# A recommender tower on one core: an eleventh table by one-hot matmuls in two of eight units, and another order of steps at the end of the last

## The chip, the core and the metric

The kernel runs on one core of a Trainium2 chip. The metric is the device time in microseconds (us) of one execution; the time of the kernel before is the median of three runs. The engines are called as in the profile: PE (matrix products; PEld is its loading of weights), DVE (vector), ACT (scalar), POOL (here it issues the gathers) and SP (issues transfers). A "q" behind a name (SPq) is the engine's queue that issues transfers.

## The reference

For each of 2048 samples one row of 128 numbers is read from each of 26 tables. With the sample's dense row these are 27 vectors; all 351 products of two different vectors, followed by the dense row, go through a tower of three layers.

```python
e = jnp.stack([tbl_0[ids[:, 0]], ..., tbl_25[ids[:, 25]]], axis=1)     # 2048 x 26 x 128
combined = jnp.concatenate([e, r_dense_x[:, None, :]], axis=1)         # 2048 x 27 x 128
interact = jnp.einsum('bfd,bgd->bfg', combined, combined)
z = interact[:, _TRIU_I, _TRIU_J]                                      # 2048 x 351
h = jnp.concatenate([z, r_dense_x], axis=1)
h = jnp.maximum(h @ W_top1 + b_top1, 0.0)                              # 479 -> 512
h = jnp.maximum(h @ W_top2 + b_top2, 0.0)                              # 512 -> 256
y = h @ W_top3                                                         # 256 -> 1
```

Ten tables have 1000 rows, eight 1250, seven 12500 and one 125000.

## The kernel before

The samples are worked off in 8 units (0 to 7) of 256. In a unit a feature (a table's 256 rows) comes into `feat` in one of two ways.

**Gathered tables (16).** POOL issues one indirect transfer for each table and each half (128 samples) of a unit: 32 for a unit, 256 in all, in one loop over units, halves and tables, into `emb`. PE transposes them into PSUM by matmuls with the identity (L491), four tables at a time: a *row bank*, `("rows", w)`. A unit has row banks 0 to 3 (first half of its samples) and 4 to 7 (second half). ACT copies each bank from PSUM to `feat` (L665). POOL may overwrite a part of `emb` once the row bank of the unit before that read it is transposed.

**Held tables (10, those of 1000 rows).** They lie in SBUF for the whole run, each split into a high and a low part of fewer bits. For a unit SP loads the ids of its samples onto every partition (`ids_row`), DVE compares them with row numbers (L778) and so makes one-hot pieces of 4 chunks x 256 samples, two for a table, into a ring of four buffers; PE multiplies the table's chunks with them (L514 high, L515 low), 16 matmuls for a table. The table's number in the unit is `("held", o)`.

When all features of a unit are there, PE makes the products in eight *product batches* `("gram", b)` of 32 samples (L531): batches 0 to 3 need the first half's row banks, 4 to 7 the second half's, and both need every held table. ACT copies each batch to SBUF (L678). SP writes the products to DRAM and reads them back so that pairs lie on partitions (`z_raw`); ACT and DVE split them into `z_h` and `z_l` (L687, L808). The tower of a unit (`l1`, `l2`, `l3`, L549 to L598) runs one unit later, between the next unit's steps. After unit 7 follow the towers of units 6 and 7, that of 7 after its products have been through DRAM: the tail.

Nothing schedules at run time: `steps(i)` writes out the order of a unit's steps, and PE, ACT and DVE each walk through that list (`plan[i]`) and do their part of each step. `whole` units (1 to 6) have the tower of the unit before in them. `"parts"` is the split of the dense features for the tower (ACT L672, DVE L786). `"next hot"` is the first two tables' one-hot pieces of the next unit.

An eleventh held table is already provided for, the last gathered one, of 1250 rows and so of 10 chunks (pieces of 4, 4 and 2). It is the *extra table*, `EXTRA` = 10, and is used in the units of `EXTRA_UNITS`, which is empty before. In such a unit the last table of row banks 3 and 7 is not gathered (`bank_count`).

Of the kernel before, what the change touches and what calls it, by code (L numbers as in the profile page):

```python
# [30 lines left out]
def dlrm_tower_kernel(nc, x_t, ids_g, ids_h, gathered, held, often, w1, b1, w2, b2, w3, out):  # L31
# [28 lines left out]
    HALF = BATCHES // UNIT  # L60
# [17 lines left out]
    NB = len(BANKS)  # L78
    RING = 3
    GRING = 2  # L80
    HOTS = 4
    OFTEN = EXTRA_UNITS

# [4 lines left out]
    def is_last(j):  # L88
        return j == UNITS - 1

    def merged(*spans):
        at = [(start + (end - start) * (n + 0.5) / len(steps), m, n, step)
              for m, (steps, start, end) in enumerate(spans) for n, step in enumerate(steps)]
        return [step for *_, step in sorted(at)]
# [3 lines left out]
    def tables_of(i):  # L98
        return list(range(NH)) + ([EXTRA] if i in OFTEN else [])
# [9 lines left out]
    def hot_steps(o):  # L109
        return [("hot", (o, q)) for q in range(len(pieces_of(o)))]  # L110

    def steps(i):
        later, last = i > 0, is_last(i)
        rows = [("rows", w) for w in range(UNIT * NB)]
        tables = tables_of(i)
        gram = [("gram", b) for b in range(BATCHES)]
        z = [("z", c) for c in range(ZC)] if later else []
        whole = later and not last
        l1 = [("l1", n) for n in range(N1)] if whole else []
        l2 = [("l2", n) for n in range(N2)] + [("weigh", 0)] if whole else []  # L120
        l3 = [("l3", 0)] if whole else []
        following = [("next hot", (o, q)) for o in range(2) for q in range(PIECES)]
        end = tables[-1]

        after = {o: [] for o in tables}
        for w in range(NB):
            after[2 * w] += [rows[w]]
        after[5] += [("dense", 0)]
        after[6] += z[:1]
        after[7] += z[1:]  # L130
        if i == 0:
            after[NH - 2] += [("weights", 0)]
        if whole:
            after[end - 1] += l1[:1] + following[:1] + rows[NB:NB + 1]
            after[end] += l1[1:2] + following[1:2] + rows[NB + 1:NB + 2] + l1[2:] + rows[NB + 2:NB + 3]
        else:
            after[end] += following[:2] + rows[NB:NB + 3]
        found = []
        for o in tables:
            found += [("held", o)]  # L140
            if o + 2 <= end:
                found += hot_steps(o + 2)
            found += after[o]
        rest = following[2:]
        if whole:
            return found + gram[:HALF] + [("parts", 0)] + rows[-1:] + rest + l2 + gram[HALF:] + l3
        found += gram[:HALF - 1] + rows[-1:] + rest + gram[HALF - 1:HALF]
        return found + ([("weights low", 0)] if i == 0 else []) + [("parts", 0)] + gram[HALF:]

    plan = [steps(i) for i in range(UNITS)]  # L150


# [30 lines left out]
    with ctx:  # L183
        placed_at = {}

        def sb(name, shape, dt):
            placed_at[name] = -(-nc.sbuf_base // 32) * 32
            return ctx.enter_context(nc.sbuf_tensor(name, shape, dt))
# [4 lines left out]
        gram = sb("gram", [ROWS_UP, PAIR, F, GROUPS], fp32)  # L193
# [679 lines left out]

SAMPLES = 256
HELD = 10
EXTRA_UNITS = ()


# [46 lines left out]
```

## Time and profile before

| | |
|---|---|
| median of three runs | 360.93 us (360.52 to 361.26) |
| the profiled execution | 359.84 us, its span 358.0 us |
| PE busy | 323.2 us, 90% of the span |
| POOL busy | 246.0 us, 69% |
| DVE busy | 250.2 us, 70% |
| ACT busy | 154.7 us, 43% |
| granted PE clock, mean | 0.995 of full |

The span goes from the first to the last instruction; the execution's own time is 1.84 us more. PE's ends are modelled: a matmul is shown as 0.28 us long while the next starts 0.12 us after it, so for PE the distance of starts is what counts. POOL's 0.30 us between two gathers counts as idle.

### The profile page before, as it was taken

What the parts mean: (1) busy time and instruction counts of PE and PEld (TensorE: products, weight loads), DVE (VectorE), ACT (ScalarE), POOL (GpSimd) and SP (SyncE); (2) the same over time, 40 slices, a digit from 0 to 9 for tenths busy, and PEclk for the clock granted to TensorE, in tenths of its full rate; (3) what the DMA queues carried; (4) which work ended last, traced back from release to release, by engine and by line L of the source; (5) the groups of instructions that cost most, each with busy time, mean ns of one, the idle gap of its engine ahead of it and who ended that gap; (6) DMA issues with size and microseconds to landing.
All of it is one profiled execution on the core that took longest, in us unless ns stands there. A gap on an engine that the chain in (4) does not pass through costs nothing.

```text
span 358.0 us, 9806 instructions
## 1 busy us (share of the span) xinstructions
PE 323.2 (90%) x4178; PEld 310.1 (87%) x4178; DVE 250.2 (70%) x299; ACT 154.7 (43%) x282; POOL 246.0 (69%) x263
## 2 busy tenths in 40 slices
PE   0687799997999999999999999998999989978996
PEld 0677689996999989998999999998999989977984
DVE  4999969963599548965599648965499546950334
ACT  3597652434323552335323453335334453343422
POOL 5777777777777777777777777777777777774000
PEclk9999999999999999999999999999999999998999
DMA  7999425622356225552346225551356325311310
GB/s 207 373 334 276 109 74 160 195 81 60 92 141 190 72 68 143 116 181 55 97 136 190 76 70 144 130 165 54 84 149 184 82 70 143 97 53 38 89 42 1
DMA packets 32522, 44.93 MB, mean 125 GB/s; under 512 B 18935, under 2 KB 20607, under 8 KB 32478
## 3 DMA queue, kind: packets, MB, share of 16 engines
q1 hardware_dynamic: 23368, 25.95, 25.3%
q0 software_dynamic: 8192, 16.79, 16.9%
q10 hardware_dynamic: 918, 1.56, 1.4%
q8 instruction: 33, 0.54, 0.6%
q14 instruction: 11, 0.09, 0.1%
HBM read 38.07 MB, written 6.20 MB: 124 GB/s over the span
## 4 chain that ended last, share of the span: by engine, by line
POOL 42%; PE 31%; issue 15%; DMA 8%; DVE 2%; ACT 1%; SPq 1%; POOLq 0%; ACTq 0%; DVEq 0%
POOL emb L465 42%; PE ps_feat L514 8%; PE ps_feat L515 7%; PE ps_gram L531 6%; DMA emb<-in_tbl,idx 4%; PE ps_mix L583 3%; PE ps_feat L491 3%; DMA products_dram<-gram 2%; DVE hot L778 1%; PE ps_mix L588 1%; DMA late_z_raw<-products_dram 1%; DMA idx<-in_ids 1%; PE ps_mix L598 1%; PE ps_mix L549 1%; SPq L379 1%
## 5 line engine op out<-in xcount | busy, mean ns | idle before, releaser
L465 POOL DMA_INDIRECT emb<-in_tbl,idx x256 | 245.3, 958 | 80.4 <-issue 75.9
L778 DVE TENSOR_TENSOR hot<-ids_row,ps_rows 128x1024 fp32r<-128x1024 int32 x160 | 184.9, 1212 | 10.4 <-PE ps_feat L515 6.6
L514 PE MATMUL ps_feat<-hot,held_h 128*128 128x256 f32 x640 | 161.7, 292 | 14.9 <-DVE held_l L756 10.3
L515 PE MATMUL ps_feat<-hot,held_l 128*128 128x256 f32 x640 | 157.0, 284 | 0.0
L514 PEld LDWEIGHTS ps_feat<-hot,held_h 128*128 128x128 f32 x640 | 123.2, 193 | 19.1 <-issue 15.6
L515 PEld LDWEIGHTS ps_feat<-hot,held_l 128*128 128x128 f32 x640 | 123.6, 193 | 0.0
L665 ACT COPY feat<-ps_feat 128x512 f32<-128x512 f32 x104 | 63.7, 619 | 108.5 <-PE ps_feat L491 58.8
L531 PEld LDWEIGHTS ps_gram<-feat 128*56 128x56 f32 x2048 | 56.4, 135 | 2.6 <-issue 1.5
L531 PE MATMUL ps_gram<-feat 128*56 128x56 f32 x2048 | 58.6, 219 | 0.0
L491 PE MATMUL ps_feat<-ident,emb 128*128 128x128 f32 x256 | 38.4, 274 | 14.2 <-DMA emb<-in_tbl,idx 14.1
L491 PEld LDWEIGHTS ps_feat<-ident,emb 128*128 128x128 f32 x256 | 28.9, 140 | 16.3 <-issue 14.2
L678 ACT COPY gram<-ps_gram 120x432 f32<-120x432 f32 x64 | 33.3, 520 | 20.6 <-PE ps_gram L531 19.4
L816 DVE TENSOR_SCALAR h_x<-ps_mix,b_sb 128x256 f32<-128x256 f32 x28 | 13.5, 482 | 26.4 <-PE ps_mix L549 26.4
L690 ACT ACTIVATE h_h<-ps_mix,b_sb 128x256 fp32r<-128x256 f32 x28 | 13.3, 474 | 42.3 <-DVE h_x L816 42.3
L549 PE MATMUL ps_mix<-z_h,w1z_h 117*128 117x256 f32 x84 | 24.3, 289 | 1.9 <-DVE z_l L808 1.7
L549 PE MATMUL ps_mix<-z_h,w1z_l 117*128 117x256 f32 x84 | 23.6, 280 | 0.0
L549 PE MATMUL ps_mix<-z_l,w1z_h 117*128 117x256 f32 x84 | 23.5, 280 | 0.0
L786 DVE TENSOR_TENSOR den_l<-dense,den_h 128x256 fp32r<-128x256 f32 x7 | 4.4, 628 | 23.9 <-ACT den_h L672 23.9
L549 PEld LDWEIGHTS ps_mix<-z_h,w1z_h 117*128 117x128 f32 x84 | 15.8, 189 | 3.1 <-DVE z_l L808 3.1
L549 PEld LDWEIGHTS ps_mix<-z_l,w1z_h 117*128 117x128 f32 x84 | 15.9, 189 | 0.0
L549 PEld LDWEIGHTS ps_mix<-z_h,w1z_l 117*128 117x128 f32 x84 | 15.8, 188 | 0.0
L801 DVE TENSOR_TENSOR h_l<-h_x,h_h 128x256 fp32r<-128x256 f32 x32 | 13.4, 419 | 1.8 <-ACT h_h L690 1.7
(107 smaller groups left out, 254.6 us busy)
## 6 DMA issues: line engine op xcount, KB each, us to landing
ids_row<-in_ids_h SPq DMA_DIRECT2D x40, 256.0 KB, 4.3
products_dram<-gram SPq DMA_DIRECT2D x30, 189.0 KB
emb<-in_tbl,idx POOLq DMA_INDIRECT x256, 2.5
held_raw<-in_held SPq DMA_DIRECT2D x8, 512.0 KB, 11.8
z_raw<-products_dram SPq DMA_DIRECT2D x84, 26.0 KB
held_raw<-in_held ACTq DMA_DIRECT2D x2, 512.0 KB, 4.6
dense<-in_dense_t SPq DMA_DIRECT2D x8, 128.0 KB, 2.1
w1z_raw<-in_W_top SPq DMA_DIRECT2D x3, 234.0 KB
```

What stands on the lines that cost most here:

```text
L465: pool.indirect_dma_start(emb[:, h, f, :], None, table, bass.IndirectOffsetOnAxis(ap=idx[:, i * UNIT + h, f:f + 1].bitcast(u32), axis=0),) ...
L491: ins = nc.tensor.transpose(ps_feat[:, slot_of(i, ("rows", k)), f * TILE:(f + 1) * TILE], emb[:, h, first + f, :], ident[:])
L514: nc.tensor.matmul(dst, high[:, first + c, :], moving, start=q == 0 and c == 0, stop=False)
L515: ins = nc.tensor.matmul(dst, low[:, first + c, :], moving, start=False, stop=ends)
L531: ins = nc.tensor.matmul(ps_gram[side * SIDE:side * SIDE + M, nth % GRING, g * M:(g + 1) * M], two, two, start=True, stop=True)
L549: ins = nc.tensor.matmul(bank_of(j, "l1", k), *term, start=c == 0 and m == 0, stop=c == ZC and m == 2)
L665: nc.scalar.copy(feat[:, b, f], src).then_inc(act_out, 1)
L678: nc.scalar.copy(*products_copy(i, b)).then_inc(gram_act, 1)
L690: nc.scalar.activation(h1_h[:, k, :], bank_of(j, kind, k), ACT.Relu, bias=b1_sb[:, k:k + 1]).then_inc(h1_high, 1)
L778: nc.vector.tensor_tensor(hot[:, n % HOTS, 0:count, :], bass.AP(ids_row, o * UC, [[SLOTS * UC, HR], [0, count], [1, UC]]), row_nums[:, num ...
L801: nc.vector.tensor_tensor(h1_l[:, k, :], h1_x[:, k % 2, :], h1_h[:, k, :].bitcast(fp32), ALU.subtract).then_inc(h1_low, 1)
L816: nc.vector.tensor_scalar(h1_x[:, k % 2, :], bank_of(j, kind, k), b1_sb[:, k:k + 1], 0.0, ALU.add, ALU.max).then_inc(h1_full, 1)
```

## The change

`EXTRA_UNITS` becomes (1, 7): the extra table is loaded once, split by ACT and DVE in unit 0, and used by one-hot matmuls in units 1 and 7, where 2 of the 32 gathers fall away. In whole units the row bank 4 goes ahead of the first part of the tower. In unit 7 the list ends with row banks 4 and 5, product batches 0 to 3, the dense parts, row banks 6 and 7, product batches 4 to 7; before it was row banks 4 to 6, batches 0 to 2, row bank 7, batch 3, the dense parts, batches 4 to 7.

```diff
         if whole:
-            after[end - 1] += l1[:1] + following[:1] + rows[NB:NB + 1]
+            after[end - 1] += rows[NB:NB + 1] + l1[:1] + following[:1]
             after[end] += l1[1:2] + following[1:2] + rows[NB + 1:NB + 2] + l1[2:] + rows[NB + 2:NB + 3]
         else:
-            after[end] += following[:2] + rows[NB:NB + 3]
+            after[end] += following[:2] + rows[NB:NB + 2 if last else NB + 3]
...
         if whole:
             return found + gram[:HALF] + [("parts", 0)] + rows[-1:] + rest + l2 + gram[HALF:] + l3
+        if last:
+            return found + gram[:HALF] + [("parts", 0)] + rows[-2:] + gram[HALF:]
         found += gram[:HALF - 1] + rows[-1:] + rest + gram[HALF - 1:HALF]
-        return found + ([("weights low", 0)] if i == 0 else []) + [("parts", 0)] + gram[HALF:]
+        return found + [("weights low", 0), ("parts", 0)] + gram[HALF:]
...
-EXTRA_UNITS = ()
+EXTRA_UNITS = (1, 7)
```

In what follows the changed kernel's lines stand two further down (L491 is L493 there).

PE at the end of unit 7, before: the last matmuls of held table 9, then row banks (L491), product batches (L531, 16 rows to a batch) and the tower of unit 6 (L549).

```order
L514 MATMUL ps_feat<-hot,held_h 128x256
L515 MATMUL ps_feat<-hot,held_l 128x256
L491 MATMUL ps_feat<-ident,emb 128x128 x12
L531 MATMUL ps_gram<-feat 56x56 x48
L491 MATMUL ps_feat<-ident,emb 128x128 x4
L531 MATMUL ps_gram<-feat 56x56 x80
L549 MATMUL ps_mix<-den_h,w1d_h 128x256
```

The same place in the changed kernel, from the last matmuls of the extra table on.

```order
L516 MATMUL ps_feat<-hot,often_h 128x256
L517 MATMUL ps_feat<-hot,often_l 128x256
L493 MATMUL ps_feat<-ident,emb 128x128 x8
L533 MATMUL ps_gram<-feat 56x56 x64
L493 MATMUL ps_feat<-ident,emb 128x128 x7
L533 MATMUL ps_gram<-feat 56x56 x64
L551 MATMUL ps_mix<-den_h,w1d_h 128x256
```

One batch and row bank 6 have changed places around the last row bank, which is one transpose shorter.

DVE at the end of unit 7, before: one-hot pieces (L778) and the three parts of `z_l` of unit 6 (L808).

```order
L778 TENSOR_TENSOR hot<-ids_row,ps_rows 128x1024 x14
L808 TENSOR_TENSOR z_l<-z_raw,z_h 117x256
L778 TENSOR_TENSOR hot<-ids_row,ps_rows 128x1024 x2
L808 TENSOR_TENSOR z_l<-z_raw,z_h 117x256 x2
L786 TENSOR_TENSOR late_den_l<-dense,late_den_h 128x256
```

The same place in the changed kernel.

```order
L780 TENSOR_TENSOR hot<-ids_row,ps_rows 128x1024 x14
L810 TENSOR_TENSOR z_l<-z_raw,z_h 117x256
L780 TENSOR_TENSOR hot<-ids_row,ps_rows 128x1024 x2
L810 TENSOR_TENSOR z_l<-z_raw,z_h 117x256 x2
L780 TENSOR_TENSOR hot<-ids_row,ps_rows 128x1024 x2
L780 TENSOR_TENSOR hot<-ids_row,ps_rows 128x512
L788 TENSOR_TENSOR late_den_l<-dense,late_den_h 128x256
```

The extra table's three pieces stand behind all of `z_l`; PE needs the first of them right after held table 9.

PE in a whole unit (unit 5 here), before: the last matmuls of held table 8, then the tower's first part.

```order
L514 MATMUL ps_feat<-hot,held_h 128x256
L515 MATMUL ps_feat<-hot,held_l 128x256
L549 MATMUL ps_mix<-den_h,w1d_h 128x256
L549 MATMUL ps_mix<-den_l,w1d_h 128x256
L549 MATMUL ps_mix<-den_h,w1d_l 128x256
```

The same place in the changed kernel.

```order
L516 MATMUL ps_feat<-hot,held_h 128x256
L517 MATMUL ps_feat<-hot,held_l 128x256
L493 MATMUL ps_feat<-ident,emb 128x128 x4
L551 MATMUL ps_mix<-den_h,w1d_h 128x256
L551 MATMUL ps_mix<-den_l,w1d_h 128x256
```

Row bank 4 now stands between the held table and the tower's first part.

## Rows read from the trace of the kernel before

**Rows 1.** The page's chain that ended last: shares of the span by engine.

```profile
POOL 42%; PE 31%; issue 15%; DMA 8%; DVE 2%; ACT 1%; SPq 1%; POOLq 0%; ACTq 0%; DVEq 0%
```

**Rows 2.** The page's costliest groups (busy, mean ns, idle before), the gathers.

```profile
L465 POOL DMA_INDIRECT emb<-in_tbl,idx x256 | 245.3, 958 | 80.4 <-issue 75.9
```

**Rows 3.** Chain in order of time, last gathers of units 5 and 7 until landed.

```profile
246.22 3.17 DMA emb<-in_tbl,idx
...
326.13 2.46 DMA emb<-in_tbl,idx
```

**Rows 4.** Timeline of PE: row banks with waits, units 1, 2, 3 and 6.

```profile
82.20 0.63 PE L491 MATMUL ps_feat<-ident,emb 128*128 128x128 f32 x4 [1.32 <-DMA emb<-in_tbl,idx]
...
87.37 0.63 PE L491 MATMUL ps_feat<-ident,emb 128*128 128x128 f32 x4 [1.03 <-DMA emb<-in_tbl,idx]
...
127.80 0.63 PE L491 MATMUL ps_feat<-ident,emb 128*128 128x128 f32 x4 [0.79 <-DMA emb<-in_tbl,idx]
...
168.13 0.63 PE L491 MATMUL ps_feat<-ident,emb 128*128 128x128 f32 x4 [0.64 <-DMA emb<-in_tbl,idx]
...
290.56 0.63 PE L491 MATMUL ps_feat<-ident,emb 128*128 128x128 f32 x4 [1.33 <-DMA emb<-in_tbl,idx]
```

**Rows 5.** Timeline of PE, unit 7: end of held table 0, row bank 0, table 1.

```profile
299.85 0.28 PE L515 MATMUL ps_feat<-hot,held_l 128*128 128x256 f32 x1
299.97 0.60 PE L491 MATMUL ps_feat<-ident,emb 128*128 128x128 f32 x4
300.32 0.36 PE L514 MATMUL ps_feat<-hot,held_h 128*128 128x256 f32 x1
```

**Rows 6.** Timeline of PE in unit 6, the tower's first part.

```profile
277.24 0.38 PE L549 MATMUL ps_mix<-z_h,w1z_h 117*128 117x256 f32 x1 [0.35 <-DVE z_l L808]
```

**Rows 7.** Timeline of PE at the end of unit 7.

```profile
319.02 1.03 PE L491 MATMUL ps_feat<-ident,emb 128*128 128x128 f32 x8
323.76 0.63 PE L491 MATMUL ps_feat<-ident,emb 128*128 128x128 f32 x4 [3.71 <-DMA emb<-in_tbl,idx]
324.32 4.22 PE L531 MATMUL ps_gram<-feat 128*56 128x56 f32 x96
...
329.28 4.52 PE L531 MATMUL ps_gram<-feat 128*56 128x56 f32 x160
```

**Rows 8.** Timeline of DVE in unit 7.

```profile
315.55 2.34 DVE L778 TENSOR_TENSOR hot<-ids_row,ps_rows 128x1024 fp32r<-128x1024 int32 x2
317.81 0.75 DVE L808 TENSOR_TENSOR z_l<-z_raw,z_h 117x256 fp32r<-117x256 f32 x2
```

**Rows 9.** Timeline of ACT at the end of unit 7.

```profile
319.21 1.59 ACT L665 COPY feat<-ps_feat 128x512 f32<-128x512 f32 x3 [2.61 <-PE ps_feat L515]
...
330.78 0.68 ACT L672 CAST late_den_h<-dense 128x256 fp32r<-128x256 f32 x1
331.35 1.19 ACT L678 COPY gram<-ps_gram 120x432 f32<-120x432 f32 x2
```

**Rows 10.** Timeline of DVE in units 0 and 1.

```profile
8.81 1.22 DVE L756 TENSOR_TENSOR held_l<-held_raw,held_h 128x1024 fp32r<-128x1024 f32 x1
...
45.81 1.94 DVE L767 TENSOR_TENSOR w1z_l<-w1z_raw,w1z_h 117x512 fp32r<-117x512 f32 x3
...
53.90 15.98 DVE L778 TENSOR_TENSOR hot<-ids_row,ps_rows 128x1024 fp32r<-128x1024 int32 x14 [2.97 <-PE ps_feat L515]
```

**Rows 11.** Timeline of ACT in unit 0, behind its weight copies.

```profile
42.67 0.66 ACT L665 COPY feat<-ps_feat 128x512 f32<-128x512 f32 x1 [3.06 <-PE ps_feat L515]
```

**Rows 12.** Timeline of POOL in units 0 and 1, two gathers.

```profile
9.22 1.62 POOL L465 DMA_INDIRECT emb<-in_tbl,idx  x1 [0.30 <-issue]
...
47.02 0.95 POOL L465 DMA_INDIRECT emb<-in_tbl,idx  x1 [0.30 <-issue]
```

**Rows 13.** Transfers by queue in 285 to 291 us: packets, MB, share.

```profile
q8 instruction: 1, 0.02, 1.7%
```

**Rows 14.** Busy us by stretch: PE, PEld, DVE, ACT, POOL, PEclk, DMA share, GB/s.

```profile
324.70:328.10 3.40, 3.40 (x80) 3.40 (x78) 0.00 (x0) 1.35 (x3) 1.89 (x2) 0.50 0.20 58
```

## The prediction

> **What bounds it now.** The chain that ended last comes first, for the engine whose work most often ends a wait: POOL with 42% of the span [rows 1]. The page's group of the gathers says why: 256 instructions of 0.958 us with 75.9/256 = 0.30 us of issue between them, so 1.25 us each and 40.0 us for a unit's 32, one behind the other; nothing but issue stands among the causes that the row names [rows 2]. The third view is the chain in order of time at a unit's end: from the start of the last gather to its landing are 2.46 us in unit 7, and 3.17 us in unit 5 [rows 3]. The fourth is PE's timeline at those landings: at its last row bank PE waits for the gather in every unit shown, 0.6 to 1.3 us, and in unit 1 once more for 1.32 us at row bank 6 [rows 4]. So POOL sets the pace and PE is close behind. From row bank 7 of unit 1 to PE's arrival at that of unit 2 are 127.80 - 0.79 - 87.37 = 39.64 us of PE work, in unit 3 likewise 168.13 - 0.64 - 127.80 = 39.69 [rows 4], against some 40.4 us of POOL.
>
> **The change, POOL.** Four gathers fall away, two in unit 1 and two in unit 7. With 1.25 us each [rows 2] every gather from unit 2 on starts 2.5 us earlier, and the last one of all 5.0 us earlier.
>
> **PE, units 1 to 6.** The extra table is 20 matmuls. Starts lie 0.12 us apart (299.85 to 299.97), a row bank of four transposes takes 0.35 us (299.97 to 300.32), so 0.09 us for one [rows 5]. An extra table costs 2.40 us, the two row banks with three tables give back 0.18. In a whole unit, row bank 4 ahead of the tower's first part gives `z_l` 0.35 us more time, as long as the stall there, 0.35 us [rows 6]; I take the stall as gone in units 1 to 6 (bounds: 0 and 0.35 us for a unit). Otherwise that reorder costs nothing as long as row bank 4 has landed. Twelve gathers follow its own in a unit, so in unit 6 it landed at 286.1 (below) - 12 x 1.25 + 2.46 = 273.6, and PE would come to it at 277.24 - 0.35 - 6 x 0.12 = 276.2: 2.6 us of cover, without which PE would wait that much there.
>
> Unit 1: PE loses its two waits (1.32 and 1.03) and works 2.40 - 0.09 - 0.35 = 1.96 us more, so it comes to row bank 7 at 87.37 - 2.35 + 1.96 = 86.98, while that bank has landed at about 84.7. PE leads the chain here. Unit 2: 86.98 - 0.09 + 39.64 - 0.35 = 126.2, the landing (127.67 before) is at 125.2. Unit 3: 126.2 + 39.3 = 165.5, the landing 168.0 - 2.5 = 165.5: PE has caught up. From there POOL leads again, 2.5 us earlier than before. Unit 6's last gather started 32 places ahead of 326.13, at 286.1; it starts at 283.6 now, lands after 2.46, and PE begins row bank 7 at about 286.4 (0.14 is for unit 0, below, 0.14 for the way from landing to start). Before it was 290.56, for a landing that came late [rows 4].
>
> **Unit 7.** From row bank 7 of unit 6 to the end of held table 9 were 319.02 - 290.56 = 28.46 us [rows 4, 7]; less a transpose this is 314.8 now. The extra table then waits for DVE. Its three pieces stand in DVE's queue behind `z_l`, which ended at 317.81 + 0.75 = 318.56, 28.0 after row bank 7, so at 314.4 now, and DVE has no gap there [rows 8]. Pieces at 2.34/2 = 1.17 us and half of that are ready at 315.6, 316.7 and 317.3; PE needs 0.96, 0.96 and 0.48 us for them, and ends at 318.2. That is 1.0 us more than the bare 2.40 (bounds of this wait: 0, if DVE is ahead, and the 1.17 of one more piece). Behind the waiting PE stand row banks 4 and 5 and the batches. Row banks 4 and 5, 0.70 us: 318.9. Batches 0 to 3: 160 matmuls took 4.52, so 128 take 3.62 [rows 7]: 322.5.
>
> Before, PE stood idle for 3.71 us at 320.05, waiting for row bank 6 [rows 7]; that is where batches 0 to 3 now lie, so their own time costs nothing up to the last landing. Two things release batch 4. First the last landing: 326.13 + 2.46 - 5.0 + 0.14 (unit 0, below) = 323.7, then transposes and ACT's copy, 0.63 [rows 7] less 0.1 and 1.59/3 = 0.53 [rows 9], so 324.9. Second ACT's queue behind batch 3: copy of batch 3 (1.19/2 = 0.60), cast of the dense part (330.78 to 331.35, 0.57), two row banks at 0.53 [rows 9], 2.2 us in all, so 324.7. Batch 3 no longer covers the last copy as it did, but the landing decides with 0.2 us to spare. Batches 4 to 7 end at 324.9 + 3.6 = 328.6. Before, the batches ended at 329.28 + 4.52 = 333.80 [rows 7]. The gain is 5.2 us. What follows (products through DRAM, the two towers) depends only on that end and moves with it.
>
> **Unit 0.** DVE splits the extra table, 1280 columns where L756 has 1024 in 1.22 us: 1.5 us. ACT copies it, as much again. Both stand behind work of unit 0; DVE then waited 2.97 us for PE [rows 10] and ACT 3.06 us [rows 11], which cover them; without that cover unit 1's one-hot pieces would start 1.5 us later. The table's load (0.66 MB) and two rows of ids stand at places of SP's queue behind the weights and behind the ids of the ten tables; they are needed in unit 1 and in unit 7, tens of us later. POOL is the one engine without slack: a gather that began inside L756 took 1.62 us where the mean is 0.958 [rows 2, 12]. L756 ran from 8.81 to 10.03, and the gather ended at 10.84, 0.81 after it [rows 10]. The new subtraction has L756's form and starts at 45.81, where the weights' first did [rows 10]; the gather that begins inside it at 47.02 [rows 12] would end at 47.3 + 0.81 = 48.11 in place of 47.97: 0.14 us (bounds 0, as that gather shows beside the weights' subtractions, and the first row's stretch of 0.68). The Trainium skill (SBUF — State Buffer, "Who interferes with whom") says that a vector instruction with both inputs in SBUF contends with a GpSimd instruction that reads SBUF, and that the later one blocks fully. By that rule the gather would start over at 47.3, 0.3 us late in all, and the sum would be 5.0 in place of 5.2; the row shows a little less than full blocking.
>
> **The sum.** -5.2 us against the profiled execution's own 359.84: 354.6. The median of the runs is 1.09 above that execution, so 360.93 - 5.2 = 355.7. Its own range is 354.9 to 356.5: the bounds of the stalls and of the stretch.
>
> **Rivals.**
>
> *A late landing.* The last gather of unit 6 was due at 286.1 + 2.46 = 288.6 and PE began at 290.56, about 1.9 late [rows 3, 4]. In the stretch around it one transfer of instructions is shown [rows 13], as there may be in any. If such a thing meets a unit's last gather in unit 6 or 7, row bank 7 of unit 6 starts at 288.3, batch 3 ends at 324.4, ACT's queue releases batch 4 at 326.6, the batches end at 330.2: gain 3.6, 357.3. For it: units 5 and 6 both show it. Against it: the instruction stream shifts against the gathers, so that it needs not meet them again.
>
> *The clock.* After the 3.71 us of idle PE ran at a granted 0.50, 1.2 GHz, for 3.4 us and did 80 matmuls [rows 14]; at full clock these take 80 x 0.0283 = 2.26. Now batch 4 follows two idles of some 0.9 us. If the clock falls there, 1.14 us are lost: 356.8. Against it: waits of 1.33 us [rows 4] left the clock at full. The Trainium skill (TensorE: Matmul & The Clock Gate, "HAM oscillation — how this bites in real kernels") says that PE left waiting for transfers is throttled and starts its next burst at half rate; the 0.50 after the long wait agrees.
>
> *PE does not catch up.* If the work added in unit 1 is still on PE in unit 6, row bank 7 stays at 290.56, batch 3 ends at 326.6, batch 4 starts at 328.8, the batches end at 332.4: gain 1.4, 359.5. It takes 2.5 us of waits that can't be used; the rows show 1.3 in unit 6 alone.
>
> *PE is the bound (slower).* If none of PE's waits can absorb the 40 matmuls, 4.80 - 0.36 = 4.4 us come on top: 365.4. This decides from the point where batch 4 starts later than before, at 330.2 (329.28 and a fifth of the 4.52 [rows 7]); the sum has it at 324.9. PE's 90% speaks for it, the waits of [rows 4, 7], 8.8 us together, against it.
>
> **Chances.** Forecast 0.63, late landing 0.16, clock 0.09, PE not caught up 0.06 (all faster by over 0.2%, about what a measurement here can tell from no change): 0.94. No difference 0.03, from a PE lag between the last two rivals. Slower 0.03. The range reaches over the first three, 354.5 to 357.9, and leaves 0.12 out.
>
> **What would show it.** Gathers of unit 2 on 2.5 us earlier, 252 of them; no wait at row bank 7 of units 1 and 2, waits again from unit 4 on; a PE wait for DVE of about a microsecond at the extra table of unit 7, none in unit 1; `z_l` stalls gone; batch 4 at 324.9 and the batches' end at 328.6; the tail as long as before (24.2 us). It is wrong if landings are not 2.5 us earlier, if PE still lags in unit 6, or if the tail grows.

## The result and the profile after

| | before | after |
|---|---|---|
| median of the runs | 361.1 us (360.52 to 361.99, 4 runs) | 355.12 us (354.91 to 355.57, 4 runs) |
| ratio, with its 95% interval | | 0.9837 [0.9818, 0.9855] |
| the profiled execution, its span | 359.84 us, 358.0 us | 354.91 us, 353.1 us |
| product batches of unit 7 end | 333.80 us | 329.80 us |
| tail behind them | 24.2 us | 23.3 us |

The change makes the kernel 6.0 us faster by the medians, 4.9 us by the profiled pair; 5.2 us were forecast, and 355.7 us for the median. The execution profiled before was a quick one of its kernel (27 others of it spread from 359.23 to 362.27 us), so more of the gain shows in the medians. Of the 4.9 us, 4.0 lie ahead of the end of unit 7's batches and 0.9 in the tail.

Page of after: the chain's shares, and the gathers in the costliest groups. They answer to [rows 1, 2].

```profile
PE 66%; POOL 21%; issue 7%; DMA 4%; DVE 1%; ACT 0%; POOLq 0%; DVEq 0%
...
L467 POOL DMA_INDIRECT emb<-in_tbl,idx x252 | 242.2, 961 | 79.1 <-issue 75.0
```

POOL's share of the chain has halved: PE now leads through units 1 to 4. The waits of PE from 40 us to the end of the batches (total, times, longest) say what it lost, before first, then after (a wait of 1.1 us for DVE in unit 0 stands in both and is left out):

```profile
PE ps_feat L491 <- DMA emb<-in_tbl,idx: 11.8, 10, 3.7
PE ps_mix L549 <- DVE z_l L808: 1.7, 5, 0.3
```

```profile
PE ps_feat L493 <- DMA emb<-in_tbl,idx: 5.7, 5, 2.0
...
PE ps_feat L516 <- ACT feat L667: 0.7, 1, 0.7
PE ps_gram L533 <- ACT feat L667: 0.6, 1, 0.6
```

The stalls at `z_l` are gone and the waits for gathers have halved. What is left stands in the timeline of PE, row bank 1 of unit 1 first and then row bank 7 of units 1 to 6 [rows 4]:

```profile
60.78 0.63 PE L493 MATMUL ps_feat<-ident,emb 128*128 128x128 f32 x4 [1.97 <-DMA emb<-in_tbl,idx]
...
89.89 0.55 PE L493 MATMUL ps_feat<-ident,emb 128*128 128x128 f32 x3
...
128.99 0.66 PE L493 MATMUL ps_feat<-ident,emb 128*128 128x128 f32 x4
168.16 0.66 PE L493 MATMUL ps_feat<-ident,emb 128*128 128x128 f32 x4
207.35 0.66 PE L493 MATMUL ps_feat<-ident,emb 128*128 128x128 f32 x4
247.73 0.63 PE L493 MATMUL ps_feat<-ident,emb 128*128 128x128 f32 x4 [1.15 <-DMA emb<-in_tbl,idx]
287.26 0.63 PE L493 MATMUL ps_feat<-ident,emb 128*128 128x128 f32 x4 [0.34 <-DMA emb<-in_tbl,idx]
```

A row without a bracket did not wait. PE carries unit 1's extra work until unit 4, and waits again at 247.73: there it has caught up.

The end of unit 7 on PE, from the extra table on [rows 7]:

```profile
316.52 0.36 PE L516 MATMUL ps_feat<-hot,often_h 128*128 128x256 f32 x1 [0.68 <-ACT feat L667]
...
319.10 1.03 PE L493 MATMUL ps_feat<-ident,emb 128*128 128x128 f32 x8
320.07 3.58 PE L533 MATMUL ps_gram<-feat 128*56 128x56 f32 x128
323.58 0.66 PE L493 MATMUL ps_feat<-ident,emb 128*128 128x128 f32 x4
325.19 0.52 PE L493 MATMUL ps_feat<-ident,emb 128*128 128x128 f32 x3 [0.96 <-DMA emb<-in_tbl,idx]
326.28 3.52 PE L533 MATMUL ps_gram<-feat 128*56 128x56 f32 x128 [0.57 <-ACT feat L667]
```

The wait of 3.71 us at row bank 6 is filled. Of the first row's wait the profile names ACT; DVE's timeline shows what it was [rows 8]:

```profile
314.50 0.75 DVE L810 TENSOR_TENSOR z_l<-z_raw,z_h 117x256 fp32r<-117x256 f32 x2
315.17 2.94 DVE L780 TENSOR_TENSOR hot<-ids_row,ps_rows 128x1024 fp32r<-128x1024 int32 x3
```

The first of the three pieces takes some 1.2 us from 315.17 and is there at about 316.4, just ahead of PE's 316.52.

### The profile page after: what moved, and what is told of

It is laid out like the page before. It is cut to its first block, busy times and chain, and to the rows that moved or that the text cites. A ratio compares the mean times of both kernels' runs of the same rounds, so it can differ in the third digit from the quotient of the medians.

```text
span 353.1 us, 9891 instructions
## 1 busy us (share of the span) xinstructions
PE 326.0 (92%) x4214; PEld 314.1 (89%) x4214; DVE 256.4 (73%) x306; ACT 156.8 (44%) x285; POOL 242.9 (69%) x259
## 3 DMA queue, kind: packets, MB, share of 16 engines
q10 hardware_dynamic: 918, 1.56, 1.3%
## 4 chain that ended last, share of the span: by engine, by line
PE 66%; POOL 21%; issue 7%; DMA 4%; DVE 1%; ACT 0%; POOLq 0%; DVEq 0%
POOL emb L467 21%; PE ps_feat L516 16%; PE ps_feat L517 16%; PE ps_mix L551 10%; PE ps_gram L533 10%; PE ps_feat L493 6%; PE ps_mix L585 4%; DMA emb<-in_tbl,idx 4%; PE ps_mix L590 1%; PE ps_feat L551 1%; DMA idx<-in_ids 1%; PE ps_mix L600 1%; DVE h_l L803 0%; POOLq L185 0%; PE ps_gram L551 0%
## 5 line engine op out<-in xcount | busy, mean ns | idle before, releaser
L467 POOL DMA_INDIRECT emb<-in_tbl,idx x252 | 242.2, 961 | 79.1 <-issue 75.0
L780 DVE TENSOR_TENSOR hot<-ids_row,ps_rows 128x1024 fp32r<-128x1024 int32 (+1 forms) x166 | 191.2, 1205 | 12.9 <-PE ps_feat L517 8.9
L667 ACT COPY feat<-ps_feat 128x512 f32<-128x512 f32 (+1 forms) x106 | 64.7, 618 | 115.9 <-PE ps_feat L493 60.0
L533 PEld LDWEIGHTS ps_gram<-feat 128*56 128x56 f32 x2048 | 54.8, 132 | 3.2 <-issue 1.3
L533 PE MATMUL ps_gram<-feat 128*56 128x56 f32 x2048 | 57.0, 216 | 0.6 <-ACT feat L667 0.6
L493 PE MATMUL ps_feat<-ident,emb 128*128 128x128 f32 x252 | 38.0, 274 | 8.4 <-DMA emb<-in_tbl,idx 8.4
L493 PEld LDWEIGHTS ps_feat<-ident,emb 128*128 128x128 f32 x252 | 28.5, 140 | 10.1 <-issue 8.2
```

What stands on the lines that cost most here:

```text
L467: pool.indirect_dma_start(emb[:, h, f, :], None, table, bass.IndirectOffsetOnAxis(ap=idx[:, i * UNIT + h, f:f + 1].bitcast(u32), axis=0),) ...
L493: ins = nc.tensor.transpose(ps_feat[:, slot_of(i, ("rows", k)), f * TILE:(f + 1) * TILE], emb[:, h, first + f, :], ident[:])
L533: ins = nc.tensor.matmul(ps_gram[side * SIDE:side * SIDE + M, nth % GRING, g * M:(g + 1) * M], two, two, start=True, stop=True)
L667: nc.scalar.copy(feat[:, b, f], src).then_inc(act_out, 1)
L780: nc.vector.tensor_tensor(hot[:, n % HOTS, 0:count, :], bass.AP(ids_row, o * UC, [[SLOTS * UC, HR], [0, count], [1, UC]]), row_nums[:, num ...
```

## The experiments

Ratios are against the kernel before on the same chip; the first four kernels ran on one chip (before: 360.81 us), the next four on another (360.81), the last four on a third (360.50).

**1. The two reorders without the table.**

```diff
-EXTRA_UNITS = (1, 7)
+EXTRA_UNITS = ()
```

> Only the two reorders, no extra table: 256 gathers as before. Theory (the last landing paces the end): the last gather starts at 326.1 as before and batch 4 follows it at 329.9 in place of 330.2, so 0.3 us faster than before, about 360.8. Rival (filling PE's 3.71 us idle at the end of unit 7 is itself the gain): about 3.5 us faster, 357.6.

362.61 us (12 runs), ratio 1.005 [1.0029, 1.007]: 1.8 us *slower* than before, so theory and rival both fell. Timeline of PE at the end of unit 7:

```profile
325.15 0.63 PE L493 MATMUL ps_feat<-ident,emb 128*128 128x128 f32 x4 [1.76 <-DMA emb<-in_tbl,idx]
329.17 1.09 PE L493 MATMUL ps_feat<-ident,emb 128*128 128x128 f32 x4 [3.40 <-DMA emb<-in_tbl,idx]
330.94 4.61 PE L533 MATMUL ps_gram<-feat 128*56 128x56 f32 x128 [0.67 <-ACT feat L667]
```

Without the table PE has nothing to do until row banks 6 and 7, and its clock is low when batch 4 comes: 128 matmuls take 4.61 us, 3.52 in the changed kernel. That is the prediction's clock rival, in a kernel that lacks the table.

**2. The table without the reorders:** the kernel before with one line changed.

```diff
-EXTRA_UNITS = ()
+EXTRA_UNITS = (1, 7)
```

> Only the extra table in units 1 and 7, both orders as before. Theory: the last landing comes 4.4 us earlier as in the changed kernel, five batches follow it in place of a copy and four batches, and the z_l stalls stay, so PE is 1 us later at the end of unit 6: 0.5 to 1 us slower than the changed kernel, 355.6 to 356.2. Rival (without the new order the matmuls of the extra table push the end of unit 7): 358 to 359.

355.40 us (6 runs), ratio 0.9845 [0.9822, 0.9867], a little under the range given: nearly all of the gain is the table's, and by these intervals the runs don't tell this kernel from the changed one (0.9837 above, 0.984 in experiment 5). Its end of unit 7:

```profile
325.47 0.52 PE L491 MATMUL ps_feat<-ident,emb 128*128 128x128 f32 x3 [1.56 <-DMA emb<-in_tbl,idx]
325.92 4.53 PE L531 MATMUL ps_gram<-feat 128*56 128x56 f32 x160
```

The batches end at 330.45, 0.65 us later than in the changed kernel's profile. Row bank 7 starts 0.28 us later here (325.19 there); the other 0.37 is the batch 3 that still lies behind the last landing, less the copy that the changed kernel waits for.

**3. The table in unit 1 alone**, and **4. in unit 7 alone**, both with the new order.

```diff
-EXTRA_UNITS = (1, 7)
+EXTRA_UNITS = (1,)
```

> Extra table in unit 1 alone, new orders. Theory: two gathers fewer are 2.5 us, less 0.65 us of longer gathers, plus 0.3 of the order: 2.2 us faster than before, 358.9; PE stands idle again at the end of unit 7. Rival (PE does not work off the added matmuls by unit 6, unit 1's table buys nothing): 0.3 us, 360.8.

359.19 us (12 runs), ratio 0.9954 [0.9935, 0.9972]. The 1.6 us hide two things: 3.4 us less than experiment 1, which has the same end, and the same loss there. Two gathers don't make all of the 3.4. In the traces the last gather starts 2.4 us earlier (324.20 for 326.57), and SP reads the products back 1.1 us sooner after their write, as in every trace with the table (see the tail, below). So the theory's 358.9 was met by luck: it put the order at a gain of 0.3 us where experiment 1 shows a loss of 1.8. Its row bank 7 of unit 7 waits 3.78 us, and the batch behind takes 4.94:

```profile
326.90 1.09 PE L493 MATMUL ps_feat<-ident,emb 128*128 128x128 f32 x4 [3.78 <-DMA emb<-in_tbl,idx]
328.66 4.94 PE L533 MATMUL ps_gram<-feat 128*56 128x56 f32 x128 [0.68 <-ACT feat L667]
```

For the other:

```diff
-EXTRA_UNITS = (1, 7)
+EXTRA_UNITS = (7,)
```

> Extra table in unit 7 alone, new orders. Theory: the last gather 2.5 us earlier less the longer gathers; PE comes later to batch 3 than in the changed kernel, since unit 6 ends later, so ACT's queue or the landing decides, whichever is later: 1.4 to 2.2 us faster than before, 358.9 to 359.7. Rival (each unit's table counts 2.5 whatever the other does): 358.3.

358.34 us (10 runs), ratio 0.9934 [0.9911, 0.9958], 4.3 us less than experiment 1: two gathers, the read 1.1 us sooner, and the clock kept up, since the extra table's 20 matmuls fill the idle time (batch 4 takes 3.52 us again). Its gain lies at the rival's 2.5 us, above the theory's range, but the rival's reason is not shown: in the traces its last gather starts only 0.9 us ahead of the kernel before (325.22 for 326.13), and another 0.9 us lie in the tail.

**5. The changed kernel once more.**

> The changed kernel once more, beside the three others of this group: 355.1 within 0.5 us. Its profile tells what varies from one execution to the next: the wait at row bank 1 of unit 1 (1.97 us), the last landing (3.27 us after its gather began) and the tail (23.3 us from the batches' end to the end of the span). If these are fixed by the program they return within 0.2 us; if they are chance, they do not.

354.80 us (5 runs), ratio 0.984 [0.9822, 0.9859]. Of the three things asked, the tail came back (23.3 us) and the other two did not: the wait at row bank 1 of unit 1 is 0.61 us, and its end of unit 7 has no wait for a landing at row banks 6 and 7:

```profile
324.15 1.29 PE L493 MATMUL ps_feat<-ident,emb 128*128 128x128 f32 x7
326.26 3.52 PE L533 MATMUL ps_gram<-feat 128*56 128x56 f32 x128 [0.82 <-ACT feat L667]
```

So ACT's queue releases batch 4 here, 2.11 us after batch 3's end, at nearly the same time as the late landing does in the other execution (326.28).

**6. A smaller stretch of POOL's gather.** ACT copies 8 of the extra table's 10 chunks to PSUM, and DVE takes them from there for the subtraction; the other two come from SBUF as before.

```diff
+                            nc.scalar.copy(ps_raw[0], often_raw[:, 0:HC, :].rearrange("p c d -> p (c d)")).then_inc(often_high, 1)
...
-                            nc.vector.tensor_tensor(often_l[:], often_raw[:], often_h[:].bitcast(fp32), ALU.subtract
+                            nc.vector.tensor_tensor(often_l[:, 0:HC, :].rearrange("p c d -> p (c d)"), ps_raw[0],
...
+                            nc.vector.tensor_tensor(often_l[:, HC:EC, :], often_raw[:, HC:EC, :],
```

> The extra table's low part is made by DVE from a copy in PSUM for 8 of its 10 chunks (one input in SBUF, as the held tables from 2 on have it), and from SBUF for the last two; ACT makes that copy in unit 0. Theory (a gather that begins inside a DVE instruction with two SBUF inputs waits for it): the gather that took 1.82 us in the changed kernel takes 0.95 to 1.1, all later ones are 0.8 us earlier, the end 0.7 us earlier than the changed kernel, 354.4. Rival (the stretch has another cause, or the end does not follow the gathers): no difference to the changed kernel, 355.1.

354.16 us (5 runs), ratio 0.9818 [0.9799, 0.9836], 0.64 us less than experiment 5 on the same chip; all five of its runs (353.5 to 354.3) lie below all five there (354.44 to 355.17). The gather that begins inside the subtraction, at 45.77, takes 0.94 us (rows of the same edit under 12), and batch 4 starts at 325.67, 0.59 us ahead of experiment 5.

**7. The table in units 6 and 7.**

```diff
-EXTRA_UNITS = (1, 7)
+EXTRA_UNITS = (6, 7)
```

> Extra table in units 6 and 7 in place of 1 and 7. Theory (PE needs the units between to work off unit 1's matmuls): PE begins row bank 7 of unit 6 at about 291.1, batch 3 ends at 327.1, ACT's queue releases batch 4 at 329.3, batches end at 332.9: 0.9 us faster than before, 360.0, nearly 5 us slower than the changed kernel. Rival (only the number of gathers counts): as the changed kernel, 355.1.

359.21 us (9 runs), ratio 0.9951 [0.9932, 0.997]: 4.4 us worse than units 1 and 7 with as many gathers saved. In the profiled execution (its slowest) PE waits for gathers up to row bank 7 of unit 5, for none after it, and batch 4 is released by ACT:

```profile
252.13 0.63 PE L493 MATMUL ps_feat<-ident,emb 128*128 128x128 f32 x4 [2.00 <-DMA emb<-in_tbl,idx]
...
329.76 0.98 PE L493 MATMUL ps_feat<-ident,emb 128*128 128x128 f32 x7
331.86 3.52 PE L533 MATMUL ps_gram<-feat 128*56 128x56 f32 x128 [1.11 <-ACT feat L667]
```

The added matmuls lie where no unit is left whose waits could take them up: the prediction's rival of a PE that does not catch up.

**8. The table in units 1, 4 and 7.**

```diff
-EXTRA_UNITS = (1, 7)
+EXTRA_UNITS = (1, 4, 7)
```

> Extra table in units 1, 4 and 7. Theory (PE and POOL are level in the changed kernel): the last landing is 2.5 us earlier, but PE comes to the end of unit 6 about 0.7 us later, and ACT's queue behind batch 3 releases batch 4 at 326.5: within 0.5 us of the changed kernel. Rival (POOL alone sets the pace): 2.5 us faster than the changed kernel, 352.6.

352.96 us (5 runs), ratio 0.979 [0.977, 0.981], 1.8 us better than experiment 5. The theory, 0.5 us at most either way, fell; the rival was nearer. In the changed kernel's first profile only 1.5 us of waits are left in units 5 and 6, less than the 2.3 us of work that a third use adds. Experiment 5's profile has more, at row bank 4 of unit 4 and at row bank 7 of units 4 to 6:

```profile
193.65 0.63 PE L493 MATMUL ps_feat<-ident,emb 128*128 128x128 f32 x4 [0.72 <-DMA emb<-in_tbl,idx]
...
207.70 0.63 PE L493 MATMUL ps_feat<-ident,emb 128*128 128x128 f32 x4 [1.45 <-DMA emb<-in_tbl,idx]
...
247.81 0.63 PE L493 MATMUL ps_feat<-ident,emb 128*128 128x128 f32 x4 [0.90 <-DMA emb<-in_tbl,idx]
...
287.86 0.63 PE L493 MATMUL ps_feat<-ident,emb 128*128 128x128 f32 x4 [0.85 <-DMA emb<-in_tbl,idx]
```

These are 3.9 us; less the 2.3 they leave 1.6 of the 1.8 us. In experiment 8's own profiled execution, the slowest of the five (354.48), PE waits for no gather after row bank 1 of unit 1. It began that bank at 61.68, 1.56 us later than experiment 5 (60.12), and no wait is left behind it to take this up, which would account for the 1.5 us that this execution lies above the median.

**9 and 10. Which of the reorders costs experiment 1 its time.** Neither has the table. The diff is that of 10 against the kernel before, row bank 4 alone; 9 is experiment 1 with this line as it was, so the new end of unit 7 alone.

```diff
-            after[end - 1] += l1[:1] + following[:1] + rows[NB:NB + 1]
+            after[end - 1] += rows[NB:NB + 1] + l1[:1] + following[:1]
```

> No extra table in any unit; of the two reorders only that at the end of unit 7. The run with both reorders and no table was 1.8 us slower than the kernel before, and its batch 4 ran at a lower clock after idles of 1.76 and 3.40 us. Theory (it is the end of unit 7: batch 3 no longer fills the wait for the last row bank, and the clock falls behind it): slower by 1.5 to 2.2 us, 362.3 to 363.0, batch 4's 128 matmuls again 4.4 us or more. Rival (row bank 4 ahead of the tower costs it, by holding PE's queue in six units): the same as before within 0.7 us, 360.1 to 361.5.

361.70 us (12 runs), ratio 1.004 [1.0023, 1.0057]: slower by 1.2 us, a little under the range given, and the rival is out. PE at the end of unit 7 and then the stretch of batch 4 (the columns as in [rows 14]):

```profile
328.62 1.09 PE L493 MATMUL ps_feat<-ident,emb 128*128 128x128 f32 x4 [3.38 <-DMA emb<-in_tbl,idx]
330.38 5.03 PE L533 MATMUL ps_gram<-feat 128*56 128x56 f32 x128 [0.68 <-ACT feat L667]
```

```profile
328.60:332.00 3.40, 2.70 (x38) 2.33 (x40) 0.00 (x0) 0.58 (x1) 0.00 (x0) 0.50 0.00 0
```

The granted clock is 0.50, 1.2 GHz, behind the wait of 3.38 us. In the kernel before the low clock fell on batches 0 to 2, ahead of the last landing [rows 14]; here it falls on batch 4, behind which the tail waits.

> The kernel before with row bank 4 ahead of the tower's first part, nothing else. Theory (POOL's pace absorbs what the stalls at z_l give back): 0 to 0.4 us faster, 360.4 to 360.8. Rival (that order costs the 1.8 us): 362.3 to 362.9.

360.73 us (12 runs), ratio 1.0006 [0.9989, 1.0022]: no difference that can be told.

**11. The changed kernel with row bank 4 back in its place.**

```diff
-            after[end - 1] += rows[NB:NB + 1] + l1[:1] + following[:1]
+            after[end - 1] += l1[:1] + following[:1] + rows[NB:NB + 1]
```

> The changed kernel with row bank 4 behind the tower's first part again, as before. Theory (POOL leads from unit 5 on, so the six stalls of 0.35 us come back and only shorten the waits at row bank 7): 354.8 to 355.4. Rival (PE leads through the middle units, 5 x 0.35 us come on top, less the waits that the change still has in unit 6): 356.0 to 356.6.

354.74 us (5 runs), ratio 0.9844 [0.9818, 0.987]: as the changed kernel. The waits of PE, in the same stretch as above:

```profile
PE ps_feat L493 <- DMA emb<-in_tbl,idx: 3.3, 4, 1.4
PE ps_mix L551 <- DVE z_l L810: 1.8, 5, 0.4
```

1.8 us at `z_l` are back, and 2.4 us of the 5.7 at the gathers are gone. Most of that 2.4 is chance, since the 1.97 us at row bank 1 of unit 1 are missing here. Experiment 5, whose wait there was short too, is the better comparison: from unit 2 to unit 6 PE waits 4.1 us for gathers there and 1.4 us here, so the stalls, and a row bank 7 of unit 1 that starts 1.1 us later here (88.84 for 87.76), came out of these waits.

**12. Units 1, 4 and 7 with the smaller stretch:** the edits of 6 and 8 together.

> The extra table in units 1, 4 and 7, and eight tenths of its low part made from a copy in PSUM. Alone the first gave 1.84 us and the second 0.64 us against the changed kernel. Theory (two different things: two gathers fewer, and one gather less stretched; both move POOL's last gather, until PE is the bound): the sum, 352.3, or 352.5 if PE without waits limits it. Rival (both draw on the same slack, PE's lead): no better than the third unit alone, 352.9 to 353.3.

352.50 us (5 runs), ratio 0.9787 [0.9762, 0.9812]: 8.0 us faster than before, the fastest kernel of the study. Against experiment 8 (0.979 [0.977, 0.981]) the intervals overlap, so whether both gains add up stays open. Timeline of DVE at the larger part of the extra table's split, then of POOL:

```profile
45.04 1.22 DVE L846 TENSOR_TENSOR often_l<-ps_mix,often_h 128x1024 fp32r<-128x1024 f32 x1
```

```profile
45.81 0.95 POOL L467 DMA_INDIRECT emb<-in_tbl,idx  x1 [0.30 <-issue]
```

The gather that begins inside this subtraction takes 0.95 us. From row bank 0 of unit 1 to batch 4 PE waits for no gather at all, and the page's chain is PE's:

```profile
PE 83%; POOL 9%; issue 3%; DMA 2%; ACT 1%; DVE 1%; ACTq 1%; DVEq 0%; POOLq 0%
```

## Why the prediction was right, step by step

**Four gathers fewer: right.** 252 gathers, the last at 321.78; before it began at 326.13 [rows 3]. That is 4.35 us earlier, not 4.86: the step that failed is the stretch in unit 0, put at 0.14 us with 0.68 as its upper bound. Timelines of POOL and DVE:

```profile
45.70 1.82 POOL L467 DMA_INDIRECT emb<-in_tbl,idx  x1 [0.30 <-issue]
```

```profile
45.22 1.48 DVE L844 TENSOR_TENSOR often_l<-often_raw,often_h 128x1280 fp32r<-128x1280 f32 x1
```

The gather lost 0.88 us, 0.74 more than the sum had; 0.51 of that is left at the last gather. The rule read from [rows 10, 12] held to 0.01 us: it ended 0.82 us after the subtraction. But the subtraction began 0.59 us earlier than assumed, at another place of the gathers' beat of 1.25. The bound should have come from the rule and not from one row: a gather that starts just after the subtraction did would lose up to 1.48 + 0.82 - 0.94 = 1.36 us. The lower bound of 0 rested on a misreading: the gather at 47.02 of [rows 12] was not stretched because it began in the last 0.08 us of one of the weights' subtractions (46.42 to 47.10), not because these stretch none (see the last section). Experiments 6 and 12 show the cause: with the larger input in PSUM the stretch is gone. The Trainium skill (SBUF — State Buffer, "Who interferes with whom") says that a vector instruction with at most one input in SBUF doesn't contend with GpSimd (outside its two-port modes), and one with two does, if GpSimd reads SBUF too; these rows agree.

**PE in units 1 to 6: right in kind.** PE led, caught up and waited again. In the profiled execution it caught up in unit 5 and not in unit 3, since it lost 1.97 us at row bank 1 of unit 1, which the sum did not have, and more right behind it. The chain in order of time shows the landing that it waited for, and the stretch behind that wait (the columns as in [rows 14]) a granted clock of 0.50, 1.2 GHz:

```profile
55.32 5.33 DMA emb<-in_tbl,idx
```

```profile
61.95:65.30 3.35, 3.35 (x18) 3.35 (x17) 2.17 (x2) 0.75 (x2) 2.44 (x3) 0.50 0.50 114
```

From row bank 1 to row bank 7 of unit 1 PE needs 29.11 us here and 27.64 in experiment 5, where the same wait is 0.61 us and the clock stays at 1.00: the low clock cost 1.5 us. There PE waits again from unit 3 on (0.15 us at 166.26), as the sum had it (165.5). So the size of that wait varies between executions. By row bank 7 of unit 5 PE waits for the gather in both, and starts it at 247.73 and 247.81, so the loss in unit 1 did not reach the end. `z_l` gave back its 1.7 us (five stalls, in units 2 to 6, where the sum counted six), but experiments 10 and 11 show that this is worth nothing at the end: POOL's landings take it up, as the sum had it from unit 3 on.

**Unit 7: right, 1.2 us late.** Row bank 7 of unit 6 came at 287.26 (286.4): its gather began at 284.17, 0.4 us behind the sum (283.6, and 0.14 for unit 0), and took 0.5 us longer to land. From there to batch 3's end 36.32 us were measured and 36.1 forecast. That includes the wait for DVE at the extra table: the profile calls 0.68 us of it idle, but by the starts, from held table 9's last matmul at 315.57 to row bank 4 at 319.10, it cost 319.10 - 315.57 - 0.12 - 2.40 = 1.0 us, as forecast. In unit 1 there was none, as forecast too. Then both releases of batch 4 were there as worked out, nearly level. ACT needs 2.11 us from batch 3's end (2.2 forecast), shown alone in experiment 5. In the profiled execution the landing decided, because it took longer than the 2.46 us of the sum; the chain and, beside it, the transfers by queue in 322 to 325 us:

```profile
321.78 3.27 DMA emb<-in_tbl,idx
```

```profile
q8 instruction: 1, 0.02, 2.1%
```

0.51 us from the gathers and 0.81 from the landing are nearly all of what put batch 4 at 326.28 in place of 324.9. This is a part of the rival *late landing*, in its milder form; whether the transfer of instructions lengthened it was not tried.

**The tail: wrong by 0.9 us, to the good.** The sum had it depend on the batches' end alone and move with it; it got shorter, 23.3 us for 24.2. The last products' write and the first read of them, on SP's queue, before and then after:

```profile
334.39 0.74 SPq L373 DMA_DIRECT2D products_dram<-gram  x2
340.52 5.18 SPq L379 DMA_DIRECT2D late_z_raw<-products_dram  x9
```

```profile
330.40 0.74 SPq L375 DMA_DIRECT2D products_dram<-gram  x2
335.43 4.37 SPq L381 DMA_DIRECT2D late_z_raw<-products_dram  x9
```

The read starts 6.13 us after the write before, 5.03 after. All four kernels without the table show 6.1, all ten profiled executions with it 5.0; the new order (experiments 1 and 9) makes no difference. What SP waits for in between is the landing of the writes:

```profile
SPq L379 <- DMA products_dram<-gram: 5.3, 1, 5.3
```

```profile
SPq L381 <- DMA products_dram<-gram: 4.2, 1, 4.2
```

In the four traces without the table a transfer of instructions (queue q14 of the profile) lies between write and read, in none of the ten with it. Whether that holds the writes back is not settled: no run here takes it apart. Net: 1.2 late, 0.9 back, 4.9 of the forecast 5.2 us. That the total comes so close is in part luck, two misses of about a microsecond that cancel.

**The rivals.** At the end of unit 7 the clock did not fall (1.00 through batches 4 to 7): there is no long wait left there. It did fall in unit 1 of the profiled execution, behind a wait of 1.97 us, where no rival had looked and later waits took it up. Experiments 1, 3 and 9 show that it falls at the end without the table in unit 7, and the price, some 1.1 to 1.5 us in batch 4, agrees with the 1.14 of the rival. The Trainium skill (TensorE: Matmul & The Clock Gate, "HAM oscillation — how this bites in real kernels") says that PE throttles behind waits for transfers; the 0.50 behind 3.38 us agrees. PE that does not catch up is experiment 7, PE as the bound nearly experiment 12; neither is this change.

## What to carry to other kernels

Where one engine leads by a little, work moved from it to the next engine is paid back by that engine's waits, but only in the units that follow: put it early (units 1 and 7 gave 6.0 us, units 6 and 7 1.6). A reorder is not good or bad by itself: the new end of unit 7 cost 1.2 us alone; with the table, which fills the idle time ahead of it, no cost is left, and the runs of experiments 2 and 5 show no clear gain either (0.9845 and 0.984). When a vector instruction meets a stream of gathers, work out the stretch from where the two fall against each other, and bound it by the whole instruction.

## What the runs showed of the hardware

In eight executions with the extra table's subtraction from SBUF a gather that began inside it ended 0.81 or 0.82 us after it, whatever its start; its durations were 1.56 to 2.21 us, 0.94 without. The weights' shorter subtractions of 512 columns, with both inputs in SBUF too, do the same. Timelines of POOL and DVE in experiment 10:

```profile
48.18 1.41 POOL L465 DMA_INDIRECT emb<-in_tbl,idx  x1 [0.30 <-issue]
```

```profile
48.09 0.69 DVE L767 TENSOR_TENSOR w1z_l<-w1z_raw,w1z_h 117x512 fp32r<-117x512 f32 x1
```

The gather ended 0.81 us after the subtraction; in experiment 9 one at 45.67 took 1.22. Where the weights' subtractions stretched none, the gather began at the very end of one, as at 47.02 before, or in the same moment as one (at 47.83 in the changed kernel, 0.94 us). Still shorter ones do it as well: the last gather of unit 6 in the changed kernel, at 284.17, began inside a subtraction of 256 columns in the tower and took 1.11 us.

The kernels with the table in units 1 and 7 also vary less: 354.2 to 355.7 us over the runs of the changed kernel and of experiments 2, 5 and 11, against 359.2 to 362.3 before. The cause was not looked for.
